# Relative-position attention: the maximum chunks of the next head half a round ahead of the scores, side items spread over the steps

## The chip, the cores and the metric

One core of one Trainium2 chip runs the whole program in one launch. The metric is the device time of one execution in microseconds (us); lower is better. Of the 4.2 ms, about 1.95 ms are the attention loop that the change touches.

## The reference, cut to what matters

The program is a two-layer transformer block sequence on 2 x 2048 tokens of width 256. Only the first attention matters here: 16 heads of 16 columns, 2 batches, so 32 (batch, head) pairs, with relative positions clipped to 20:

```python
idx = jnp.clip(pos[None, :] - pos[:, None], -MAX_REL, MAX_REL) + MAX_REL
rk2, rv2 = rel_k[idx], rel_v[idx]
attn1 = jnp.einsum('bhqd,bhkd->bhqk', q, k)
attn2 = jnp.einsum('bhqd,qkd->bhqk', q, rk2)
attn = jax.nn.softmax((attn1 + attn2) / scale, axis=-1)
w1 = jnp.einsum('bhqk,bhkd->bhqd', attn, v)
w2 = jnp.einsum('bhqk,qkd->bhqd', attn, rv2)
out = (w1 + w2).transpose(0, 2, 1, 3).reshape(B, S, E) @ Wo.T + bo
```

The softmax is guarded: the largest score of each query is subtracted before the exponential. Outside a band of some 166 queries around each key tile the relative term is a constant per side and is folded into the keys; inside it is added by hand.

## The kernel before, in words

`attention` (line 322) holds keys on the partitions and queries on the free axis. The loop runs 8 passes (`Fori`, one register per engine); a pass unrolls 4 heads `u`; a head has 32 **steps**, 2 halves of 1024 queries times 16 key tiles `kt` of 128 keys. `attention_plan` (line 295) lists the 128 steps of a pass. Heads 0 and 2 are called even here, 1 and 3 odd.

Two heads are under way at once. In step `f` the kernel works on

- the **scores** of this head: PE multiplies 128 x 1024 scores into one of two PSUM tiles (`scores`, line 556; it runs one step ahead, so step `f` issues the scores of `f+1`), DVE adds the band where the key tile has one (`add_band`, line 861), ACT takes the exponential (line 714) and copies its window for the relative values (line 678), PE multiplies by the values two steps at a time (`value_products`, line 591);
- the **maximum chunks** of the next head: PE multiplies the same kind of scores again, without the guard, in two chunks `c` of 512 queries into a ring of three PSUM banks (`maximum_chunk`, line 579), DVE adds the band where there is one (`add_chunk_band`, line 815) and takes the running maximum (`chunk_maximum`, line 827; the first key tile of a half is a copy). After a half POOL reduces over the partitions (line 767) and makes two guard rows (lines 795, 797), which SP copies into the next head's stack at step 8 of a half (`guard`, line 428);
- in some odd steps a side **item** (`item_products`, line 607), which takes a bank of the same ring: in even heads 11 band items (`BAND_ITEMS`, 16 columns of the band each, the last one 6) for the next pair of heads, in odd heads 4 value items (`VALUE_ITEMS`, relative values of the previous pair). ACT copies an item out of the ring a step later (`copy_item`, line 682).

Every engine's order is written out by hand. PE, step `f`: scores of `f+1`; chunk 0; in even steps the value products of `f-2` and `f-1`; chunk 1; the item if the step has one. DVE, step `f`: band of chunk 0; band of the scores `f+1`; maximum of chunk 0; band of chunk 1; maximum of chunk 1. A bank of the ring may be written again when its user three places earlier has been read: by DVE's maximum for a chunk, by ACT's copy for an item (`ring_order`, line 308, `wait_until_read`, line 571). The ring's length over two heads must be a multiple of three, so an odd head leaves one place unused.

A key tile `kt` has a band from query 128 kt - 19 to 128 kt + 146. In the first half key tiles 0 to 8 have one, in the second 7 to 15: 18 of the 32 steps of a head. By widths they are 6 of 166, 2 of 147 and 1 of 19 queries in each half for the scores; for the chunks key tiles 0 to 4 touch chunk 0 and 3 to 8 chunk 1 in the first half (3 and 4 touch both, with 147 and 19 queries), and mirror-wise in the second: 7 to 12 chunk 0, 11 to 15 chunk 1. A matmul is cut in two where the key tile's own first query lies inside it (`segments`, line 279).

SP issues all DMAs in the order of the steps: at step 2 of a half the stores of the half before, and in the first half also the next stack; at step 8 the guard rows; at the step of the last band item it waits for that item and reloads `qband` (12 DMAs); at the step of the last value item it waits for ACT's copy of it and stores the relative values (8 DMAs).

Of the kernel before, what the change touches and what calls it, by code (L numbers as in the profile page):

```python
# [22 lines left out]
CH = 512  # L23
NCH = T // CH
CPB = S // CH
KT = S // P
# [227 lines left out]
KS = NPT * HD  # L254
# [20 lines left out]
def half_window(half, kt):  # L275
    return window(half * HALF, (half + 1) * HALF, kt)


def segments(a, b, step, kt):

    out = []
    for q0 in range(a, b, step):
        cut = min(max(P * kt, q0), q0 + step)
        out += [(c, d, early) for c, d, early in ((q0, cut, 0), (cut, q0 + step, 1)) if d > c]
    return out
# [4 lines left out]
VG = P // 4  # L290
VALUE_ITEMS = [("value", w, w + WV) for w in range(0, VG, WV)]
REL_OUT = 2 * 4 * 16


def attention_plan():

    steps = []
    for u in range(HEADS):  # L300
        todo = VALUE_ITEMS if u % 2 else BAND_ITEMS
        for s in range(STEPS):
            item = todo[s // 2] if s % 2 and s // 2 < len(todo) else None
            steps.append((u, s // KT, s % KT, item))
    return steps


def ring_order(plan):


    order = []
    for f, (u, half, kt, item) in enumerate(plan):
        order += [("chunk", 2 * f), ("chunk", 2 * f + 1)]
        if item is not None:
            order.append(("item", sum(st[3] is not None for st in plan[:f])))
        elif half == 0 and kt == 9 and u % 2:
            order.append(("unused", u))
    assert len(order) % NRING == 0
    return order


def attention(nc, t, scratch, tables, outs):
# [6 lines left out]
    with ExitStack() as ctx:  # L329
# [28 lines left out]
        again_rdy, again_added, again_read = sem("again_rdy"), sem("again_added"), sem("again_read")  # L358
# [6 lines left out]
        plan = attention_plan()  # L365
        NS = len(plan)
        NW = sum(half_window(s // KT, s % KT) is not None for s in range(STEPS))
        chunks = [(half, kt, c) for half in range(2) for kt in range(KT) for c in range(2)]
        NC = len(chunks)

        def chunk_window(half, kt, c):
# [13 lines left out]
        def chunk_ring(f, c):  # L385
            return ring[place["chunk", 2 * f + c] % NRING]
# [4 lines left out]
        def user_before(op):  # L391

            n = place[op] - NRING
            while n >= 0 and order[n][0] == "unused":
                n -= NRING
            return order[n] if n >= 0 else ("chunk", order[n][1] - 2 * NS)

        def items_before(f):

            return sum(st[3] is not None for st in plan[:f])  # L400
# [16 lines left out]
        with nc.Block() as block:  # L417
            @block.sync
            def _(sp):
# [79 lines left out]
                sp.wait_ge(qband_in, QBAND_INC * (2 + NH // 2) + ONE)  # L499
                sp.wait_ge(rel_out, REL_OUT * (1 + NH // 2) + ONE)  # L500

            def scores_of(out, a, b, u, kt, rows):
                for c, d, early in segments(a, b, CH, kt):
                    mm = nc.tensor.matmul(out[:, c - a:d - a], k[early][u][0:rows, kt * P:(kt + 1) * P],  # L504
                                          q[u][0:rows, c:d], start=True, stop=True)
                return mm

            def band_products(acc, w0, w1):
                for w in range(w0, w1):
                    mm = nc.tensor.matmul(  # L510
                        acc[:, (w - w0) * 2 * KT:(w - w0 + 1) * 2 * KT].rearrange("p (h t) -> p h t", h=2),
                        ktab[0 if w < PAD else 1][:, W - 1 - w:W - 1 - w + P],
                        qband[:, :, w:w + (KT - 1) * P + 1:P], start=True, stop=True)
                return mm
# [21 lines left out]
            def _(pe):  # L536
# [9 lines left out]
                for n, (half, kt, c) in enumerate(chunks):  # L546
# [6 lines left out]
                    a = half * HALF + c * CH  # L553
# [16 lines left out]
                with pe.Fori(0, NH // HEADS) as j:  # L570
                    def wait_until_read(op):

                        kind, n = user_before(op)
                        if kind == "chunk":
                            pe.wait_ge(again_read, j * 2 * NS + NC + n + 1 + ONE)
                        else:
                            pe.wait_ge(item_act, j * ITEMS + NB + n + 1 + ONE)

                    def maximum_chunk(f, c):

                        u, half, kt = plan[f][:3]
                        nxt = (u + 1) % HEADS
                        if half == 0 and kt == 0 and c == 0:

                            pe.wait_ge(stack_in[nxt], (j * STACK_INC + (STACK_INC * 2 if nxt == 0 else STACK_INC)) + ONE)

                        wait_until_read(("chunk", 2 * f + c))
                        a = half * HALF + c * CH
                        scores_of(chunk_ring(f, c), a, a + CH, nxt, kt, KS).then_inc(again_rdy, 1)

                    def value_products(f):

                        u, half, kt = plan[f][:3]
                        if kt == 0:

                            pe.wait_ge(o_read, j * 2 * HEADS + 2 * u + half + ONE)
                            pe.wait_ge(v_rdy, j * HEADS + u + 1 + ONE)
                        pe.wait_ge(exp_done, j * NS + f + 1 + ONE)
                        for a, b, early in segments(half * HALF, (half + 1) * HALF, QG, kt):
                            a, b = a - half * HALF, b - half * HALF  # L600
                            g = a // QG
                            mm = nc.tensor.matmul(oacc[g * VC:(g + 1) * VC, a - g * QG:b - g * QG],  # L602
                                                  v[u % 2][:, early, kt * VC:(kt + 1) * VC], prob[f % NPROB][:, a:b],
                                                  start=(kt == 0), stop=(kt == KT - 1), skip_group_check=True)
                        mm.then_inc(pv_done, 1)

                    def item_products(f):
                        u, _, _, item = plan[f]
                        kind, w0, w1 = item
                        n = items_before(f)  # L610

                        wait_until_read(("item", n))
                        if kind == "band":
                            if w0 == 0:
                                pe.wait_ge(qband_in, j * 2 * QBAND_INC + QBAND_INC * (2 + u // 2) + ONE)
                            mm = band_products(item_ring(n), w0, w1)
                        else:
                            if item == VALUE_ITEMS[0]:

                                pe.wait_ge(window_rdy, j * HEADS * NW + (u // 2) * 2 * NW + ONE)  # L620
                            mm = value_band_products(item_ring(n), w0, w1, (u // 2 + 1) % 2)
                        mm.then_inc(item_rdy, 1)

                    for f, st in enumerate(plan):
                        scores(f + 1, j)
                        maximum_chunk(f, 0)
                        if f and f % 2 == 0:
                            value_products(f - 2)
                            value_products(f - 1)
                        maximum_chunk(f, 1)  # L630
                        if st[3]:
                            item_products(f)
                    value_products(NS - 2)
                    value_products(NS - 1)
# [13 lines left out]
            def _(act):  # L648
# [15 lines left out]
                with act.Fori(0, NH // HEADS) as j:  # L664
# [17 lines left out]
                    def copy_item(f):  # L682
# [9 lines left out]
                        else:  # L692
                            if item == VALUE_ITEMS[0]:

                                act.wait_ge(rel_out, j * 2 * REL_OUT + REL_OUT * (u // 2) + ONE)
                            copy_values(item_ring(n), w0, w1, j * ITEMS + NB + n + 1)
# [27 lines left out]
                passes = NH // HEADS  # L724
                act.wait_ge(rel_out, 2 * REL_OUT * passes + ONE)
                for n, (_, w0, w1) in enumerate(VALUE_ITEMS):
# [84 lines left out]
            def _(dve):  # L811
# [15 lines left out]
                def chunk_maximum(acc, chunk, added, before, reduced=None):  # L827


                    half, kt, c = chunk  # L830
                    if added is not None:
                        dve.wait_ge(again_added, added + ONE)
                    here = kmax[half][:, c * CH:(c + 1) * CH]
                    if kt == 0:

                        if reduced is not None:
                            dve.wait_ge(all_max, reduced + ONE)
                        nc.vector.tensor_copy(here, acc[:]).then_inc(again_read, 1)
                    else:

                        dve.wait_ge(again_read, before + ONE)
                        nc.vector.tensor_tensor(here, here, acc[:], ALU.max).then_inc(again_read, 1)  # L842
# [30 lines left out]
                with dve.Fori(0, NH // HEADS) as j:  # L873
                    for f, (u, half, kt, item) in enumerate(plan):
                        nxt = u + 1
# [1603 lines left out]
```

## Time and profile before

| | |
|---|---|
| median of 3 runs | 4175.95 us (4172.15 to 4180.11) |
| the profiled execution | 4175.81 us, span of the trace 4173.8 us, so 2.0 us lie around it |
| PE matmul busy | 3523.6 us (84%) |
| DVE busy | 2729.2 us (65%) |
| ACT busy | 2081.0 us (50%) |
| mean granted TensorE clock | 0.917 |
| line 842, maximum of a chunk | 1980 of 683 ns, 1302.0 us |
| line 870, band of the scores | 577 of 310 ns, 178.8 us |
| line 824, band of a chunk | 726 of 285 ns, 206.7 us |
| line 714, exponential | 1024 of 1024 ns, 1038.0 us |

Shares of the whole span mix stages, and within the attention loop they mix steps with and without bands and items. An instruction's busy time overlaps the next one's on the same engine, so the prediction counts from start to start. Each pass repeats the one before it almost to the nanosecond, so one pass stands for all.

### The profile page before, as it was taken

To read this page: it belongs to the slowest core of one execution; us is meant where nothing else is said; L and a number is where in the kernel's file an instruction comes from. 1 tells how busy PE (TensorE), PEld (TensorE's weight loads), DVE (VectorE), ACT (ScalarE), POOL (GpSimd) and SP (SyncE) were. 2 spreads that over 40 slices of the span, in tenths; PEclk is the share of its full clock that TensorE was granted. 3 is DMA by queue.
4 is the path that set the end of the run, shared out by engine and by line. 5 is a ranking of instruction groups with operands and counts; after the bars stand their busy time and mean duration, and the time that the engine had idled before them with its cause. 6 is when DMAs were issued, how large, how long until landed. Compare 5 with 4: busy or idle time off the path is not lost. (4 is left out here: it accounts for less than half of the span.)

```text
span 4173.8 us, 90504 instructions
## 1 busy us (share of the span) xinstructions
PE 3523.6 (84%) x30380; PEld 2239.3 (54%) x30380; DVE 2729.2 (65%) x5190; ACT 2081.0 (50%) x3040; POOL 826.1 (20%) x497
## 2 busy tenths in 40 slices
PE   7589999999999999999974659986978972899990
PEld 4244444444444444444441348855766642799990
DVE  6578788887878888787862634453326763457773
ACT  6266666666666666666640222222225531346661
POOL 0423222222322222232220000000000000523436
PEclk9599999999999999999996679998999995999995
DMA  6411111111111111111115020100000003236654
GB/s 215 131 56 38 27 33 40 30 37 40 37 28 33 40 29 38 40 38 28 33 44 166 0 68 23 27 0 21 0 26 1 1 0 105 97 125 226 231 197 125
DMA packets 188843, 258.29 MB, mean 62 GB/s; under 512 B 72186, under 2 KB 147930, under 8 KB 182618
## 3 DMA queue, kind: packets, MB, share of 16 engines
q1 hardware_dynamic: 170989, 174.17, 14.2%
q0 software_dynamic: 17376, 78.13, 5.3%
q8 instruction: 253, 4.15, 0.4%
q14 instruction: 225, 1.84, 0.1%
HBM read 196.73 MB, written 68.29 MB: 63 GB/s over the span
## 5 line engine op out<-in xcount | busy, mean ns | idle before, releaser
L842 DVE TENSOR_TENSOR att_kmax<-att_kmax,ring 128x512 f32<-128x512 f32 x1980 | 1302.0, 683 | 194.4 <-PE ring L504 181.5
L714 ACT ACTIVATE att_prob<-score 128x1024 f32<-128x1024 f32 x1024 | 1038.0, 1024 | 581.3 <-DVE score L870 361.4
L504 PE MATMUL ring<-att_q,att_k 96*128 96x512 bf16 (+3 forms) x2508 | 773.7, 360 | 47.0 <-DVE att_kmax L842 26.9
L504 PE MATMUL score<-att_q,att_k 128*128 128x512 bf16 (+3 forms) x2434 | 629.3, 353 | 45.6 <-issue 29.2
L602 PE MATMUL oacc<-att_prob,att_v 128*32 128x256 f32 (+1 forms) x8704 | 559.2, 377 | 0.0
L504 PEld LDWEIGHTS ring<-att_q,att_k 96*128 96x128 bf16 x2508 | 234.6, 98 | 470.9 <-DVE att_kmax L842 238.3
L602 PEld LDWEIGHTS oacc<-att_prob,att_v 128*32 128x32 f32 x8704 | 266.8, 109 | 273.3 <-issue 172.4
L767 POOL PARTITION_ALL_REDUCE att_allmax<-att_kmax x66 | 214.2, 3245 | 987.8 <-DVE att_kmax L842 981.9
L1985 POOL DMA_INDIRECT slots<-moe_xtok,places x64 | 64.1, 1002 | 1426.3 <-ACT moe_xtok L2172 1407.1
L504 PEld LDWEIGHTS score<-att_q,att_k 128*128 128x128 bf16 x2434 | 218.3, 101 | 212.2 <-ACT att_prob L714 47.5
L824 DVE TENSOR_TENSOR ring<-ring,att_band 128x147 f32<-128x147 f32 (+2 forms) x726 | 206.7, 285 | 150.0 <-PE ring L504 119.9
L510 PE MATMUL ring<-att_qband,ktab 96*128 96x32 bf16 x2822 | 192.5, 235 | 40.7 <-DMA att_qband<-q_parts 26.8
L510 PEld LDWEIGHTS ring<-att_qband,ktab 96*128 96x128 bf16 x2822 | 162.7, 115 | 106.9 <-DVE att_kmax L842 62.5
L795 POOL TENSOR_TENSOR att_ghi<-att_allmax,att_nothing 1x1024 bf16<-1x1024 f32 x64 | 120.5, 1882 | 463.8 <-issue 463.8
L2208 DVE TENSOR_TENSOR moe_wl<-moe_raw,moe_wh 128x2048 fp32r<-128x2048 f32 x80 | 140.6, 1759 | 104.0 <-ACT moe_wh L2125 104.0
L870 DVE TENSOR_TENSOR score<-score,att_band 128x166 f32<-128x166 f32 (+2 forms) x577 | 178.8, 310 | 29.7 <-PE ring L504 18.8
L678 ACT ACTIVATE att_pwin<-att_prob 128x166 f32<-128x166 f32 (+2 forms) x576 | 181.7, 317 | 0.0
L521 PE MATMUL ring<-att_pwin,vtab 128*16 128x32 f32 (+1 forms) x5644 | 137.2, 232 | 13.5 <-DVE att_kmax L842 8.7
L2125 ACT ACTIVATE moe_wh<-moe_raw 128x2048 fp32r<-128x2048 f32 x80 | 118.4, 1482 | 55.2 <-DMA moe_raw<-in_experts_down 44.9
L521 PEld LDWEIGHTS ring<-att_pwin,vtab 128*16 128x16 f32 x5644 | 126.1, 103 | 31.5 <-DVE att_kmax L842 21.9
L797 POOL TENSOR_TENSOR att_glo<-att_allmax,att_ghi 1x1024 bf16<-1x1024 f32 x64 | 136.2, 2128 | 5.0
L1512 DVE TENSOR_SCALAR lk_em<-lk_ek 128x1024 f32<-128x1024 f32 x32 | 22.2, 695 | 163.1 <-ACT lk_ek L1489 163.1
(268 smaller groups left out, 6457.7 us busy)
## 6 DMA issues: line engine op xcount, KB each, us to landing
att_qband<-q_parts SPq DMA_DIRECT2D x216, 64.0 KB, 2.2
att_q<-q_parts SPq DMA_DIRECT2D x216, 64.0 KB, 2.2
att_k<-k_late SPq DMA_DIRECT2D x216, 64.0 KB, 2.2
att_k<-k_early SPq DMA_DIRECT2D x216, 64.0 KB, 2.2
slots<-in_blank SPq DMA_DIRECT2D x1, 9984.0 KB, 33.8
moe_xg<-slots SPq DMA_DIRECT2D x39, 256.0 KB, 2.9
results<-moe_y SPq DMA_DIRECT2D x39, 256.0 KB, 2.2
ffn_wb<-router_rows SPq DMA_DIRECT2D x64, 128.0 KB, 3.3
```

What stands on the lines that cost most here:

```text
L504: mm = nc.tensor.matmul(out[:, c - a:d - a], k[early][u][0:rows, kt * P:(kt + 1) * P], q[u][0:rows, c:d], start=True, stop=True)
L510: mm = nc.tensor.matmul(acc[:, (w - w0) * 2 * KT:(w - w0 + 1) * 2 * KT].rearrange("p (h t) -> p h t", h=2), ktab[0 if w < PAD else 1][:, W ...
L521: return nc.tensor.matmul(cols.rearrange("p (h t) -> p h t", h=2)[:, :, t0:t1], vtab[:, w, :], win[:, :, t0 + first:t1 + first, w], start= ...
L602: mm = nc.tensor.matmul(oacc[g * VC:(g + 1) * VC, a - g * QG:b - g * QG], v[u % 2][:, early, kt * VC:(kt + 1) * VC], prob[f % NPROB][:, a: ...
L678: nc.scalar.activation(pwin[u // 2][:, u % 2, kt, w0:w0 + q1 - q0], prob[f % NPROB][:, q0 - half * HALF:q1 - half * HALF], ACT.Copy).then_ ...
L714: nc.scalar.activation(prob[f % NPROB][:], score[f % 2][:], ACT.Exp, scale=0.25).then_inc(exp_done, 1)
L767: nc.gpsimd.partition_all_reduce(allmax[:], kmax[n % 2][:], P, RMAX).then_inc(all_max, 1)
L797: nc.gpsimd.tensor_tensor(glo[:], allmax[0:1, :], ghi[:], ALU.subtract).then_inc(glo_rdy, 1)
L824: nc.vector.tensor_tensor(o, o, band_of(pair, hd, kt, w0, w0 + q1 - q0), ALU.add).then_inc(again_added, 1)
L842: nc.vector.tensor_tensor(here, here, acc[:], ALU.max).then_inc(again_read, 1)
L870: nc.vector.tensor_tensor(o, o, band_of(u // 2, u % 2, kt, w0, w0 + q1 - q0), ALU.add).then_inc(band_added, 1)
L2208: nc.vector.tensor_tensor(wl[i][:, a:b, :], src[:, a:b, :], wh[i][:, a:b, :].bitcast(F32), ALU.subtract).then_inc(wl_rdy, 1)
```

## The change

The key tiles of the maximum chunks are walked from tile 8 on: step `n` of a half takes key tile (n + 8) mod 16 for the chunks, while the scores still take key tile `n`. The copy that starts a half's maximum moves with it. So the chunks have their bands in steps 8 to 15 and 0 of the first half, and in steps 15 and 0 to 7 of the second. The items move from steps 1, 3, 5, ... to a list: the 11 of an even head to 1, 3, 7, 9, 13, 15, 19, 21, 23, 27, 29, the 4 of an odd head to 1, 3, 7, 9. The unused place of the ring moves from step 9 to step 11. SP's two waits on a last item move with the items (steps 21 to 29 and 7 to 9). The chunks before the loop are walked in the same turned order.

```diff
+ITEM_STEPS = [1, 3, 7, 9, 13, 15, 19, 21, 23, 27, 29]
+TURNED = KT // 2
 def attention_plan():
         for s in range(STEPS):
-            item = todo[s // 2] if s % 2 and s // 2 < len(todo) else None
+            steps_of = ITEM_STEPS[:len(todo)] if u % 2 else ITEM_STEPS
+            item = todo[steps_of.index(s)] if s in steps_of else None
 def ring_order(plan):
-        elif half == 0 and kt == 9 and u % 2:
+        elif half == 0 and kt == 11 and u % 2:
             order.append(("unused", u))
 def attention(nc, t, scratch, tables, outs):
-        chunks = [(half, kt, c) for half in range(2) for kt in range(KT) for c in range(2)]
+        chunks = [(half, (n + TURNED) % KT, c) for half in range(2) for n in range(KT) for c in range(2)]
                     def maximum_chunk(f, c):
-                        scores_of(chunk_ring(f, c), a, a + CH, nxt, kt, KS).then_inc(again_rdy, 1)
+                        scores_of(chunk_ring(f, c), a, a + CH, nxt, (kt + TURNED) % KT, KS).then_inc(again_rdy, 1)
                 def chunk_maximum(acc, chunk, added, before, reduced=None):
-                    if kt == 0:
+                    if kt == TURNED:
                         if reduced is not None:
                             dve.wait_ge(all_max, reduced + ONE)
```

## Rows read from the trace of the kernel before

**Rows 1.** Timeline of POOL, the reductions that end heads (start, length, engine, line)

```profile
1071.14 3.25 POOL L767 PARTITION_ALL_REDUCE att_allmax<-att_kmax  x1 [11.34 <-DVE att_kmax L842]
...
1131.28 3.25 POOL L767 PARTITION_ALL_REDUCE att_allmax<-att_kmax  x1 [14.88 <-DVE att_kmax L842]
...
1189.37 3.25 POOL L767 PARTITION_ALL_REDUCE att_allmax<-att_kmax  x1 [10.59 <-DVE att_kmax L842]
```

**Rows 2.** Busy time by stretch: length, then PE, PEld, DVE, ACT, POOL, granted clock

```profile
1154.00:1171.00 17.00, 16.96 (x144) 6.77 (x145) 14.86 (x24) 11.51 (x13) 3.25 (x1) 1.00 0.09 18
...
1175.00:1187.00 12.00, 11.39 (x106) 5.06 (x102) 11.86 (x31) 8.69 (x15) 3.70 (x2) 1.00 0.01 1
```

**Rows 3.** Timeline of PE, odd head: value products six pairs of steps apart

```profile
1154.36 1.07 PE L602 MATMUL oacc<-att_prob,att_v 128*32 128x256 f32 x16
...
1171.40 1.07 PE L602 MATMUL oacc<-att_prob,att_v 128*32 128x256 f32 x16
```

**Rows 4.** Timeline of PE, even head: band items (L510), two value products (L602)

```profile
1069.55 1.07 PE L602 MATMUL oacc<-att_prob,att_v 128*32 128x256 f32 x18
...
1072.73 1.09 PE L510 MATMUL ring<-att_qband,ktab 96*128 96x32 bf16 x16 [0.28 <-DVE att_kmax L838]
...
1076.60 1.09 PE L510 MATMUL ring<-att_qband,ktab 96*128 96x32 bf16 x16
...
1080.82 1.10 PE L510 MATMUL ring<-att_qband,ktab 96*128 96x32 bf16 x16 [0.27 <-DVE att_kmax L842]
...
1085.08 1.08 PE L510 MATMUL ring<-att_qband,ktab 96*128 96x32 bf16 x16 [0.28 <-DVE att_kmax L842]
...
1089.15 1.09 PE L510 MATMUL ring<-att_qband,ktab 96*128 96x32 bf16 x16
...
1090.83 1.07 PE L602 MATMUL oacc<-att_prob,att_v 128*32 128x256 f32 x16
...
1093.00 1.08 PE L510 MATMUL ring<-att_qband,ktab 96*128 96x32 bf16 x16
```

**Rows 5.** Timeline of PE, odd head: value items (L521), the value product behind the last

```profile
1132.86 2.02 PE L521 MATMUL ring<-att_pwin,vtab 128*16 128x32 f32 x80 [0.28 <-DVE att_kmax L838]
...
1137.79 2.03 PE L521 MATMUL ring<-att_pwin,vtab 128*16 128x32 f32 x86
...
1148.34 2.01 PE L521 MATMUL ring<-att_pwin,vtab 128*16 128x32 f32 x80 [0.28 <-DVE att_kmax L842]
...
1151.04 1.08 PE L602 MATMUL oacc<-att_prob,att_v 128*32 128x256 f32 x18
```

**Rows 6.** Timeline of DVE, steps 25 to 29 of an odd head, all with both bands

```profile
1176.65 0.33 DVE L824 TENSOR_TENSOR ring<-ring,att_band 128x166 f32<-128x166 f32 x1
1176.89 0.33 DVE L870 TENSOR_TENSOR score<-score,att_band 128x166 f32<-128x166 f32 x1
1177.13 1.27 DVE L842 TENSOR_TENSOR att_kmax<-att_kmax,ring 128x512 f32<-128x512 f32 x2
1178.32 0.33 DVE L824 TENSOR_TENSOR ring<-ring,att_band 128x166 f32<-128x166 f32 x1
...
1181.05 0.17 DVE L824 TENSOR_TENSOR ring<-ring,att_band 128x19 f32<-128x19 f32 x1
1181.26 0.69 DVE L842 TENSOR_TENSOR att_kmax<-att_kmax,ring 128x512 f32<-128x512 f32 x1
...
1182.78 0.31 DVE L824 TENSOR_TENSOR ring<-ring,att_band 128x147 f32<-128x147 f32 x1
1183.12 0.69 DVE L842 TENSOR_TENSOR att_kmax<-att_kmax,ring 128x512 f32<-128x512 f32 x1
1183.73 0.33 DVE L870 TENSOR_TENSOR score<-score,att_band 128x166 f32<-128x166 f32 x1
```

**Rows 7.** Timeline of PE, first instruction of a pass

```profile
1192.13 1.03 PE L504 MATMUL score<-att_q,att_k 128*128 128x128 bf16 x3 [4.24 <-issue]
```

**Rows 8.** Timeline of SP's queue, odd head: stores of the value items, guard row behind them

```profile
1150.99 6.10 SPq L460 DMA_DIRECT2D band_sums<-att_rel  x8
1157.20 0.56 SPq L432 DMA_DIRECT2D att_q<-att_ghi  x1
```

## The prediction

> **What bounds the kernel now.** The chain that ended last covers only the tail of the program, so I cut the attention loop into heads, and heads into stretches. The reductions on POOL come 60.14 us apart over an even head and 58.09 us over an odd one [rows 1]; 16 of each make up the loop, but for the ends of its passes. The busy times by stretch then show two kinds of steps [rows 2]. Where there are neither bands nor items, PE is busy for all but 0.04 of 17.00 us and DVE is not. Where every step has both bands, DVE is busy 11.86 of 12.00 us and PE waits now and then. So the bound changes sides within a head; an even spread could cover one side's work with the other's. PE's plain pair of steps costs 2.84 us (17.04 us for six pairs) [rows 3]. With a band item it costs 3.85 without bands and 3.87 with both; the item therefore costs 1.01 us [rows 4]. A pair with a value item costs 4.93 [rows 5].
>
> DVE's prices, from start to start [rows 6]: a maximum 0.60 (two in 1.19); a score band 0.24; a chunk band 0.24 where the score band of the next step stands between it and its own maximum, but 0.35 where that maximum follows at once (0.34 in the row of 147 columns, 0.36 in those of 166), 0.21 if it is 19 wide. From these, steps 25 to 28 come to 1.67 + 1.67 + 1.87 + 1.88 = 7.09 us; the rows give 7.08. DVE is bound there with nothing left over.
>
> One more thing shows in the items. Item intervals are 3.87, 4.22, 4.26, 4.07 and 3.85 [rows 4]: an item takes the bank of the chunk 1 of the step before, and where that chunk has a band, the item starts 0.35 late (0.21 for 19 columns). And the first item of a head, behind nine DVE-bound steps, starts 3.18 us after the value product, against 2.17 later: DVE is 1.0 us behind and PE pays that once.
>
> **The change, part by part.** No instruction is added or removed; only order changes.
>
> *DVE's steps.* A step with a score band alone now costs 0.24 + 1.19 = 1.43, one with a chunk band 0.35 + 1.19 = 1.54, two chunk bands 1.75. The old pairs cost 3.3 to 3.8 with both bands, 2.38 with none. The turn also loses something: eight chunk-0 bands a head no longer have a score band behind them and cost 0.35 instead of 0.24, up to 0.9 us. PE's pair with half the bands I take as 2.87, between 2.84 and 2.84 + 0.04 by the rows with and without bands; the cut matmuls hide there already.
>
> *Even head, from first item to first value item.* Items 1 to 3, 7 to 9, 27 to 29: 3.87 each, 11.6. Items with one plain pair between (3 to 7, 15 to 19, 23 to 27): 2.87 + 3.87 = 6.74 each, 20.2. Items at 13, 15, 21 and 23 stand behind a banded chunk 1 and pay 0.35: 9 to 13 7.09, the other three 4.22 each, 12.7. Then 29 to the first value item: 6 columns instead of 16, and a 19-wide band in step 0, 2.87 + 3.87 - 0.63 + 0.21 = 6.3. Sum 57.9, against 60.14: 2.2 us gained. DVE has slack in all item pairs (2.9 to 3.4 against 3.85), and the lag of one plain pair (3.1 to 3.3 against 2.87) is worked off in it.
>
> *Odd head.* Items 1, 3, 7, 9: 4.93 + (2.87 + 4.93) + 4.93 = 17.7, and 2.70 to the next value product [rows 5]. The items now end in step 9, and what follows is DVE's: steps 10 to 31 are 22 x 1.19 = 26.2, 14 wide chunk bands 4.9, narrow ones 0.9, score bands 2.3, together 34.3 us, over PE's 11 pairs of 2.87 = 31.6. With 0.1 at the start and 1.8 until the first item of the next head, the head takes 56.6, against 58.09: 1.5 gained. The four value items lie in steps without chunk bands, so this head is evened least.
>
> *The same walk over the old order* gives 60.1 and 58.0 us, so it leaves out under 0.1 us a head.
>
> *Ends of a pass.* PE stands 4.24 us and then runs the first matmuls at half pace (1.03 for a product of about 0.6) [rows 7]; both stay. Head 0's first item gains a 19-wide band ahead of it, 0.2 lost. In head 3 the pass ends with the exponential of step 31, so what DVE saves in the last two steps (3.6 against 3.0) does not count. Per pass: 2.0 + 1.5 + 2.2 + 0.9 = 6.6 us; eight passes 53 us. For frictions of the new order I take off 0.1 us a head, 3 us.
>
> *SP and POOL.* In odd heads the eight stores of 6.10 us leave their place ahead of the guard row [rows 8] and come behind it; in even heads the 12 loads of `qband` move from step 21 to 29, behind the guard and ahead of step 2's stores, and are wanted a whole head later. The bound is nothing to a gain of a few us if a guard row was ever late, and a loss of as much if step 2's stores were; the waits in PE's rows are for maxima and for nothing that SP brings [rows 4, 5], so nothing. POOL's order is the same. DVE's wait for all band items at an odd head's start now comes three steps behind the last item instead of eleven; ACT copies it within one step: nothing, at worst one maximum (0.6) per even head, 10 us. The chunks before the loop are DVE-bound in either order: nothing.
>
> **Sum.** 4175.8 us of the profiled execution (0.1 under the median) less 50: **4126 us**.
>
> By these rows a dependent add starts 0.35 after its band and an unrelated one 0.24 after [rows 6]. The Trainium skill, page "VectorE: DVE Perf Modes", section "The DRAIN you can't avoid", has the next DVE op wait for the pipeline whether or not a semaphore stands between, and the semaphore cost nothing extra. By that rule of the Trainium skill the wait between band and maximum would be free; this case's rows do not agree, and it is a rival below.
>
> **The rivals.**
>
> *Lag at every change of side (slower).* The 1.0 us that a first item pays now could be paid by each item that follows an item-less pair: four in an even head, two in an odd one, six in two heads where I count one at most. Six times 1.0 us in each of 16 pairs of heads are 96 us, against the 53 gained: 43 us slower, about 4219 us. It decides at 53/96 = 0.55 us an item. For it: items do wait for maxima today, 0.27 us idle in the rows [rows 4]. Against: that lag grew over nine steps of 0.25 us excess, one pair brings 0.4 at most. 10%.
>
> *Nothing to speak of.* The loss of 0.9 us at the chunk-0 bands, the 0.35 waits of four items instead of two and half of that lag together eat the gain: within 8 us of 4176. 7%.
>
> *All on PE.* If no item and no chunk waited for DVE, heads would cost 10 x 3.85 + 3.2 + 5 x 2.84 = 55.9 and 4 x 4.93 + 12 x 2.84 = 53.8: 8.5 us less in two heads, 136 us, 4040 us. Against: DVE's 34.3 over 31.6 in the odd head. 4%.
>
> *A dependent add costs no more than another.* Then each wide chunk band ahead of its maximum is 0.11 cheaper: 14 in an odd head, 4 item waits in an even one, 2.0 us, 32 in all: 4094 us. 3%. It is what the Trainium skill's rule of that section would make of the change.
>
> **How the numbers follow.** My case has 76%; its own bounds are 4116 us (no frictions, the plain pair at 2.84 and the chunk band at 0.34) and 4155 us (frictions of 1 us a head). The range of 4088 to 4180 us takes in my case, the dependent add and most of the no-change case; all-on-PE and the lag are left out. A measurement tells 0.2%, some 8 us, from no change. Faster: 0.76 + 0.03 + 0.04 = 0.83; same 0.07; slower 0.10.
>
> **What would show it.** Right: reductions about 57.9 and 56.6 us apart; item intervals near 3.87, 4.22 and 6.74; DVE starts 0.35 between chunk band and maximum, no idle time on DVE from step 10 to 23 of an odd head; the busy count of every line as before. Wrong: intervals over an item-less pair above 7.3 (lag); odd heads near 54 (all on PE); PE waiting for guard rows or for `qband`; DVE waiting for ACT's band copy at an odd head's start.

## The result, and the profile of the changed kernel

The changed kernel takes 4167.16 us (median of 15 runs, 4159.37 to 4171.2) against 4176.06 for the kernel before (15 runs): the ratio is 0.9978, with an interval of 0.997 to 0.9986. That is 9 us faster where 50 were forecast. The profiled execution took 4166.93 us. In the profile every line from the plan on has moved down by 3: L842 is now L845, L870 is L873, L824 is L827, L504 is L507, L510 is L513.

First the timeline of POOL in the kernel after, the reductions that end heads (start, length, engine, line, idle time before):

```profile
1067.22 3.25 POOL L770 PARTITION_ALL_REDUCE att_allmax<-att_kmax  x1 [10.49 <-DVE att_kmax L845]
...
1126.48 3.25 POOL L770 PARTITION_ALL_REDUCE att_allmax<-att_kmax  x1 [15.33 <-DVE att_kmax L845]
...
1184.31 3.25 POOL L770 PARTITION_ALL_REDUCE att_allmax<-att_kmax  x1 [10.53 <-DVE att_kmax L845]
```

An even head takes 59.26 us and an odd one 57.83; before it was 60.14 and 58.09 [rows 1], and the forecast had 57.9 and 56.6. So 0.9 of 2.2 us and 0.3 of 1.5 us came. From the first exponential of a head to that of the next, in the mean of passes 2 to 7, heads 0 to 3 went from 62.87, 58.10, 60.15 and 62.50 us to 62.63, 57.85, 59.25 and 62.58: 1.3 us a pass, not 6.6. Heads 1 and 2 repeat from pass to pass within 0.04 us; head 0 does not. In the kernel before it took 61.4 us in pass 7 and 63.8 in passes 2 and 8. TensorE stands some 4 us at the turn of a pass [rows 7]; behind that its granted clock was at the lower level (0.5, 1.2 GHz) for 3.4 us of the head of 61.4 and for 10.2 and 11.3 us of those of 63.8.

The page's costliest groups show why VectorE's idle time is a poor witness here. Three groups of the kernel before (instructions, busy, mean ns, idle time before them and what ended it):

```profile
L842 DVE TENSOR_TENSOR att_kmax<-att_kmax,ring 128x512 f32<-128x512 f32 x1980 | 1302.0, 683 | 194.4 <-PE ring L504 181.5
...
L824 DVE TENSOR_TENSOR ring<-ring,att_band 128x147 f32<-128x147 f32 (+2 forms) x726 | 206.7, 285 | 150.0 <-PE ring L504 119.9
...
L870 DVE TENSOR_TENSOR score<-score,att_band 128x166 f32<-128x166 f32 (+2 forms) x577 | 178.8, 310 | 29.7 <-PE ring L504 18.8
```

The same three of the kernel after:

```profile
L845 DVE TENSOR_TENSOR att_kmax<-att_kmax,ring 128x512 f32<-128x512 f32 x1980 | 1299.4, 682 | 97.1 <-PE ring L507 75.5
...
L827 DVE TENSOR_TENSOR ring<-ring,att_band 128x166 f32<-128x166 f32 (+2 forms) x726 | 206.9, 285 | 92.0 <-PE ring L507 90.8
...
L873 DVE TENSOR_TENSOR score<-score,att_band 128x166 f32<-128x166 f32 (+2 forms) x577 | 181.2, 314 | 128.4 <-PE ring L507 123.0
```

The idle time ahead of the maxima halved, 97.3 us less; ahead of the score bands 98.7 us came back. These rows book a wait on the instruction that stands first behind it, and the turn put another one there.

**The even head.** Timeline of TensorE in the kernel after: the band items, the first value item at the end:

```profile
1068.80 1.09 PE L513 MATMUL ring<-att_qband,ktab 96*128 96x32 bf16 x16 [0.36 <-DVE att_kmax L841]
...
1072.67 1.09 PE L513 MATMUL ring<-att_qband,ktab 96*128 96x32 bf16 x16
...
1079.54 1.10 PE L513 MATMUL ring<-att_qband,ktab 96*128 96x32 bf16 x16
...
1083.39 1.10 PE L513 MATMUL ring<-att_qband,ktab 96*128 96x32 bf16 x16
...
1090.85 1.09 PE L513 MATMUL ring<-att_qband,ktab 96*128 96x32 bf16 x16 [0.56 <-DVE att_kmax L845]
...
1095.07 1.09 PE L513 MATMUL ring<-att_qband,ktab 96*128 96x32 bf16 x16 [0.29 <-DVE att_kmax L845]
...
1102.11 1.10 PE L513 MATMUL ring<-att_qband,ktab 96*128 96x32 bf16 x16 [0.21 <-DVE att_kmax L845]
...
1106.31 1.10 PE L513 MATMUL ring<-att_qband,ktab 96*128 96x32 bf16 x16 [0.27 <-DVE att_kmax L845]
...
1110.54 1.10 PE L513 MATMUL ring<-att_qband,ktab 96*128 96x32 bf16 x16 [0.29 <-DVE att_kmax L845]
...
1117.41 1.08 PE L513 MATMUL ring<-att_qband,ktab 96*128 96x32 bf16 x16
...
1121.27 0.51 PE L513 MATMUL ring<-att_qband,ktab 96*128 96x32 bf16 x6
...
1128.07 2.00 PE L524 MATMUL ring<-att_pwin,vtab 128*16 128x32 f32 x80 [0.36 <-ACT att_pwin L681]
```

Subtract each start from the next. Behind a pair with an item the intervals are as forecast: 3.87, 3.85, 4.22, 4.20, 4.23, 3.86. Behind a pair without one they are 6.87, 7.46, 7.04, 6.87 and 6.80, against 6.74, 7.09, 6.74, 6.74 and 6.3. The excess of 0.13, 0.37, 0.30, 0.13 and 0.50 us is 1.43, the whole of what the head lacks (59.27 from the first row to the last, 57.9 forecast). In four of the five the item, or a chunk ahead of it, waits for a maximum; the value item's own wait of 0.36 is for ScalarE.

**The odd head.** From the first value item to the value product behind the last, 20.42 us (1128.07 to 1148.49) were taken and 20.4 forecast; the 1.2 us that it lacks lie behind that, in VectorE's run. Timeline of VectorE in the kernel after, from the last value item on:

```profile
1148.60 0.34 DVE L827 TENSOR_TENSOR ring<-ring,att_band 128x166 f32<-128x166 f32 x1 [1.27 <-PE ring L507]
1148.98 0.69 DVE L845 TENSOR_TENSOR att_kmax<-att_kmax,ring 128x512 f32<-128x512 f32 x1
1149.93 0.69 DVE L845 TENSOR_TENSOR att_kmax<-att_kmax,ring 128x512 f32<-128x512 f32 x1 [0.26 <-PE ring L507]
1150.58 0.32 DVE L827 TENSOR_TENSOR ring<-ring,att_band 128x147 f32<-128x147 f32 x1
1150.93 0.69 DVE L845 TENSOR_TENSOR att_kmax<-att_kmax,ring 128x512 f32<-128x512 f32 x1
...
1152.57 0.69 DVE L845 TENSOR_TENSOR att_kmax<-att_kmax,ring 128x512 f32<-128x512 f32 x1
1153.43 0.32 DVE L827 TENSOR_TENSOR ring<-ring,att_band 128x147 f32<-128x147 f32 x1 [0.17 <-PE ring L507]
```

VectorE stands idle for 1.27 us beside TensorE's last item: it could not work ahead into the items' time. Its chain for the rest of the head begins 0.11 us behind the value product (1148.49, 1148.60), as forecast. But two of its chunks then come late: 0.95 us lie between the two maxima of step 10 (1148.98, 1149.93) and 0.86 behind one of step 11 (1152.57, 1153.43), where a maximum costs 0.60. Timeline of TensorE, the same place:

```profile
1148.49 1.07 PE L605 MATMUL oacc<-att_prob,att_v 128*32 128x256 f32 x16
...
1151.68 0.39 PE L507 MATMUL ring<-att_q,att_k 96*128 96x512 bf16 x1 [0.49 <-DVE att_kmax L845]
1152.00 1.07 PE L605 MATMUL oacc<-att_prob,att_v 128*32 128x256 f32 x16
...
1154.84 1.07 PE L605 MATMUL oacc<-att_prob,att_v 128*32 128x256 f32 x16
```

The chunk of step 12 waits 0.49 us for a maximum: the empty place at step 11 leaves the ring one bank short there.

**The first pass.** TensorE's waits between 190 and 310 us of the kernel after (us in total, times, longest):

```profile
PE score L507 <- DMA att_q<-att_glo: 8.2, 1, 8.2
```

In the kernel before it is 5.9. In both, SyncE issues those guard rows from 244.6 us on, behind its wait for the copies of the pad heads (heads 0 to 3 copied behind the last head, so that the loop may read ahead past it). So the chunks ahead of it that the turn made faster gained nothing in the first pass. The wait costs more than its own time: the granted clock was at 0.5 (1.2 GHz) from 241.1 to 254.7 us in the kernel after, from inside the wait to 7.6 us behind it, and from 245.5 to 252.3 in the kernel before.

### The profile page after: what moved, and what is told of

Its sections match the earlier page's. It is cut to its first block and busy times, and to the rows that moved or that the text cites. A ratio compares the mean times of both kernels' runs of the same rounds, so it can differ in the third digit from the quotient of the medians.

```text
span 4164.9 us, 89903 instructions
## 1 busy us (share of the span) xinstructions
PE 3490.4 (84%) x30067; PEld 2237.9 (54%) x30380; DVE 2754.1 (66%) x5190; ACT 2083.8 (50%) x3040; POOL 826.4 (20%) x497
## 5 line engine op out<-in xcount | busy, mean ns | idle before, releaser
L845 DVE TENSOR_TENSOR att_kmax<-att_kmax,ring 128x512 f32<-128x512 f32 x1980 | 1299.4, 682 | 97.1 <-PE ring L507 75.5
L507 PE MATMUL ring<-att_q,att_k 96*128 96x512 bf16 (+3 forms) x2508 | 764.2, 359 | 46.6 <-DVE att_kmax L845 28.2
L507 PE MATMUL score<-att_q,att_k 128*128 128x512 bf16 (+3 forms) x2121 | 557.9, 348 | 60.9 <-issue 38.5
L605 PE MATMUL oacc<-att_prob,att_v 128*32 128x256 f32 (+1 forms) x8704 | 560.6, 377 | 0.0
L507 PEld LDWEIGHTS ring<-att_q,att_k 96*128 96x128 bf16 x2508 | 231.2, 97 | 476.4 <-DVE att_kmax L845 208.0
L507 PEld LDWEIGHTS score<-att_q,att_k 128*128 128x128 bf16 x2434 | 221.9, 101 | 186.7 <-issue 44.1
L827 DVE TENSOR_TENSOR ring<-ring,att_band 128x166 f32<-128x166 f32 (+2 forms) x726 | 206.9, 285 | 92.0 <-PE ring L507 90.8
L873 DVE TENSOR_TENSOR score<-score,att_band 128x166 f32<-128x166 f32 (+2 forms) x577 | 181.2, 314 | 128.4 <-PE ring L507 123.0
L513 PE MATMUL ring<-att_qband,ktab 96*128 96x32 bf16 x2822 | 192.5, 235 | 58.1 <-DMA att_qband<-q_parts 26.4
L513 PEld LDWEIGHTS ring<-att_qband,ktab 96*128 96x128 bf16 x2822 | 162.2, 115 | 121.3 <-DVE att_kmax L845 81.8
L693 ACT ACTIVATE att_band<-ring 128x512 f32<-128x512 f32 (+1 forms) x176 | 100.8, 573 | 64.5 <-PE ring L513 64.5
## 6 DMA issues: line engine op xcount, KB each, us to landing
slots<-in_blank SPq DMA_DIRECT2D x1, 9984.0 KB, 33.8
```

The source lines that it names most:

```text
L513: mm = nc.tensor.matmul(acc[:, (w - w0) * 2 * KT:(w - w0 + 1) * 2 * KT].rearrange("p (h t) -> p h t", h=2), ktab[0 if w < PAD else 1][:, W ...
L827: nc.vector.tensor_tensor(o, o, band_of(pair, hd, kt, w0, w0 + q1 - q0), ALU.add).then_inc(again_added, 1)
L873: nc.vector.tensor_tensor(o, o, band_of(u // 2, u % 2, kt, w0, w0 + q1 - q0), ALU.add).then_inc(band_added, 1)
```

## The experiments

All of them were timed in five rounds beside the kernel before. Head times run from the first exponential of head 2 (even) or head 1 (odd) of a pass to that of the next head, in the mean of passes 2 to 7. (The 60.66 of before_late is a mean with two passes of 61.7; the others take 60.15 to 60.17.)

| kernel | us, median | ratio to before, interval | even head | odd head |
|---|---|---|---|---|
| the change | 4167.16 | 0.9978, 0.997 to 0.9986 | 59.25 | 57.85 |
| turn_only | 4162.33 | 0.9966, 0.9952 to 0.9979 | 58.45 | 58.15 |
| items_only | 4184.98 | 1.0023, 1.0013 to 1.0034 | 60.32 | 58.51 |
| chunk_first | 4208.91 | 1.0083, 1.007 to 1.0097 | 59.85 | 59.67 |
| chunk_between | 4214.16 | 1.0095, 1.008 to 1.0111 | 60.42 | 59.40 |
| place_behind | 4163.41 | 0.997, 0.9959 to 0.9981 | 59.25 | 57.58 |
| pads_early | 4161.67 | 0.9965, 0.9951 to 0.9978 | 59.25 | 57.84 |
| late_wait | 4165.29 | 0.9968, 0.9956 to 0.998 | 59.24 | 57.84 |
| before_late | 4173.73 | 0.9987, 0.9978 to 0.9996 | 60.66 | 58.08 |
| matched | 4130.38 | 0.9896, 0.9881 to 0.9911 | 58.37 | 56.51 |
| odd_apart | 4140.56 | 0.9911, 0.9896 to 0.9926 | 58.38 | 56.85 |
| even_dealt | 4148.85 | 0.9924, 0.991 to 0.9937 | 59.26 | 56.51 |
| even_double | 4142.48 | 0.992, 0.9906 to 0.9934 | 58.95 | 56.52 |
| matched_pads | 4124.66 | 0.9879, 0.9864 to 0.9894 | 58.37 | 56.50 |

**The two halves alone.** turn_only turns the chunks and leaves the items where they were; items_only deals the items and does not turn.

turn_only, the unused place back at step 9:

```diff
-ITEM_STEPS = [1, 3, 7, 9, 13, 15, 19, 21, 23, 27, 29]
+ITEM_STEPS = list(range(1, 23, 2))
```

items_only:

```diff
-TURNED = KT // 2
+TURNED = 0
```

> The turn of the maximum chunks alone, with the items back in steps 1, 3, ... 21 and 1, 3, 5, 7 and the unused place of the ring in step 9. Theory A (an item waits for the maximum of the chunk issued behind the value products, so each pair without an item ahead of an item leaves 0.1 to 0.4 us of DVE's lag to that item): even heads have one run of items, no lag inside it, and take about 58.0 us; odd heads 58.0; together 1.1 us less than the change's 117.1, so 4145 to 4155 us. Rival B (the turn itself is what eats the gain, by the chunk-0 bands that lost their cover, and the spread of the items is what is left of it): 4172 us or more. Rival C (the two parts only work together): near the kernel before, 4176.

> The spread of the items alone, chunks walked from key tile 0 as before. Theory A: every item that now follows a DVE-bound pair without an item pays part of 1.0 us: item 3 to 7 about 8.0 us, 23 to 27 about 7.3, odd heads' 3 to 7 about 9.3; even heads 59.4, odd heads 59.1 us, in all 118.5 for two against 118.2 before: 4176 to 4190 us. Rival B: the spread gains by itself, 4160 us or less. Rival C: near the kernel before, 4176.

The turn alone gains 13 us, more than the whole change, though less than theory A had; both its rivals fell. Dealing alone loses 10, as theory A of items_only had it, but in other heads: the even one is 0.9 us longer than forecast there and the odd one 0.6 shorter. By the heads, the turn takes 1.7 us from an even head and nothing from an odd one; dealing on top of it costs the even head 0.8 and takes 0.3 from the odd one. The even spread, meant as the other half of the gain, is a loss in every even head.

**Another order inside a step.** chunk_first issues a step's second chunk ahead of the value products, chunk_between between the two of them, so that an item's bank has its maximum sooner.

```diff
+                        maximum_chunk(f, 1)
                         if f and f % 2 == 0:
                             value_products(f - 1)
-                        maximum_chunk(f, 1)
```

> The change, and in even steps PE issues chunk 1 ahead of the two value products instead of behind them; the ring stays. Theory A: the maximum of chunk 1 is done long before the item, so items behind a banded chunk 1 no longer wait (intervals 13 to 15 and 19 to 21 fall from 4.22 to about 3.9) and item-less pairs leave less lag (9 to 13 falls from 7.46 to under 7.1); plain pairs pay up to 0.2 us because chunk 1 now waits for the bank of the chunk three earlier. Even heads about 57.9, odd heads 57.6 to 57.9: 4140 to 4158 us. Rival D (the ring of three banks sets the items' waits, whatever the order on PE): intervals of 4.22 stay and the time is 4165 us or more.

> The change, and in even steps PE issues chunk 1 between the two value products. Theory A: items no longer wait behind a banded chunk 1 (4.22 falls to about 3.95), and chunk 1 does not wait for its bank; but PE changes over between value products and scores once more in each pair, about 0.1 us a pair where PE is the bound. Even heads 58.0 to 58.6, odd heads 57.6 to 58: 4150 to 4168 us. Rival D (the ring sets the waits): intervals of 4.22 stay and the time is 4170 us or more.

Both kernels are slower than any other, 42 and 47 us above the change. The items' own waits did what theory A had: from the item of step 13 to that of step 15 it takes 3.78 us in chunk_first and 4.03 in chunk_between, not 4.22. So rival D, by which the ring sets them whatever the order, came true in its time alone. What theory A had too low is the pair without an item: in steps of an odd head whose chunks have no band the value products come 3.27 us apart in chunk_first and 3.09 in chunk_between, against 2.87. The page's groups for chunk_first:

```profile
L507 PE MATMUL ring<-att_q,att_k 96*128 96x512 bf16 (+3 forms) x2508 | 724.4, 358 | 109.0 <-DVE att_kmax L845 93.4
...
L513 PE MATMUL ring<-att_qband,ktab 96*128 96x32 bf16 x2822 | 192.6, 235 | 33.8 <-DMA att_qband<-q_parts 28.1
```

TensorE's idle time ahead of items fell from 58.1 us in the change (26.4 of it for a DMA) to 33.8, and most of what is left is two waits for a DMA, 28.1 us together. But its idle time ahead of chunks rose from 46.6 to 109.0 us, 93.4 of it for maxima: the wait went from the items to the plain chunks, of which there are more. In chunk_between it did not: that idle time is 35.0 us. There the value products themselves take longer:

```profile
L605 PE MATMUL oacc<-att_prob,att_v 128*32 128x256 f32 (+1 forms) x8704 | 662.0, 382 | 0.0
```

In the change they take 560.6 us. The 101 us more are 0.2 for each of 512 pairs, and no wait shows ahead of them.

**The unused place.** place_behind puts the unused ring place of an odd head right behind the item of step 9.

```diff
-        elif half == 0 and kt == 11 and u % 2:
+        if half == 0 and kt == 9 and u % 2:
```

> The change, with the unused ring place of an odd head put behind the item of step 9 and not into step 11. Theory A (the empty place at step 11 leaves a ring two deep, and the chunk of step 12 waits there for a maximum): the stretch from the value item of step 10 to that of step 14 takes 6.1 us and not 6.35, an odd head some 57.6 us and not 57.84, the kernel 4162 to 4166 us, 1 to 5 below the change. Rival (from step 10 on VectorE's own chain sets the odd head, wherever the place lies): the stretch gets shorter by nothing that the head shows, 57.8 us, and the kernel stays at 4165 to 4169.

The stretch took 6.08 us (value products at 1146.63 and 1152.71) against 6.35, the odd head 57.58 against 57.85. Theory A held: the place was worth 0.27 us an odd head.

**Items where VectorE is the bound.** matched deals no items among others. The band items stand in one row around the steps whose chunks have bands, the value items in the steps where VectorE's chain is the longer one; place_behind is in it.

```diff
-ITEM_STEPS = [1, 3, 7, 9, 13, 15, 19, 21, 23, 27, 29]
+BAND_STEPS = [7, 9, 11, 13, 15, 17, 19, 21, 23, 25, 27]
+VALUE_STEPS = [9, 11, 17, 19]
```

> The change, with its band items at steps 7, 9, ... 27 and its value items at steps 9, 11, 17, 19, so that each item's step is followed by one without an item and no item lies in steps 28 to 31, and with the unused place behind the item of step 9. Theory A (an item costs nothing more where VectorE has slack beside it, and the dealt steps cost what they do since the items also stand where VectorE has none): an even head takes 57.6 to 58.4 us, an odd one 56.4 to 57.2, and the kernel 4115 to 4145 us. Rival (every change between a pair with an item and one without costs some 0.15 to 0.4 us, wherever it stands): an even head 59.0 to 59.8, an odd one 57.8 to 58.4, and the kernel 4160 to 4190 us.

4130.38 us: theory A held in all three numbers. Its text speaks of each item's step being followed by one without; that is true of steps, but no pair between two band items is without an item. Timeline of POOL in matched:

```profile
1054.47 3.25 POOL L771 PARTITION_ALL_REDUCE att_allmax<-att_kmax  x1 [13.99 <-DVE att_kmax L846]
...
1112.84 3.25 POOL L771 PARTITION_ALL_REDUCE att_allmax<-att_kmax  x1 [15.80 <-DVE att_kmax L846]
...
1169.33 3.25 POOL L771 PARTITION_ALL_REDUCE att_allmax<-att_kmax  x1 [13.90 <-DVE att_kmax L846]
```

58.37 and 56.49 us: near the 57.9 and 56.6 that had been forecast for the change. Heads 0 to 3 of passes 2 to 7 take 61.13, 56.51, 58.37 and 61.24 us, 6.4 us a pass below the kernel before. Part of head 0's share is the granted clock: in passes 5 to 7 it was at 1.2 GHz for 3.1, 2.7 and 6.1 us of the head, which took 59.8, 59.9 and 60.8 us, and for 7.8 to 9.6 us of heads of 61.5 to 62.4 in the others behind the first.

**Even and odd taken apart.** even_dealt is matched with the band items at the steps of the change; odd_apart is matched with the value items at 11, 15, 19, 23.

> The kernel of items at 7 to 27 and 9 to 19, with the band items back at the steps of the change (1, 3, 7, 9, 13, 15, 19, 21, 23, 27, 29). Theory A (an even head loses by the five single pairs without an item that stand among its items, whatever the odd heads do): an even head takes 59.1 to 59.4 us, an odd one 56.4 to 56.7, and the kernel 4140 to 4150 us. Rival (the even heads of the change were long by what their odd neighbours handed on): an even head 58.2 to 58.6, and the kernel 4128 to 4136.

> The kernel of items at 7 to 27 and 9 to 19, with the four value items at steps 11, 15, 19 and 23 instead of 9, 11, 17 and 19: each behind a pair without an item, all in the steps where VectorE is the bound. Theory A (in an odd head it is the side that counts: TensorE's item is free where VectorE's chain is the longer one): an odd head takes 56.0 to 56.8 us, against 56.51, and the kernel 4118 to 4135. Rival (an item that follows a pair without one pays 0.15 to 0.4 us, wherever it stands): an odd head 57.0 to 57.7, and the kernel 4138 to 4152.

even_dealt: 59.26 and 56.51 us, theory A. An even head loses its 0.9 us by its own dealt items. odd_apart fell between: the odd head's 56.85 is 0.05 past A's end, its 4140.56 in the rival's range. So both have a part, as I read it: the items gain 0.7 us against the 57.58 of place_behind by their place beside VectorE's longer chain, and lose 0.35 against matched by standing apart (two of the four steps differ as well). Timeline of TensorE in odd_apart, the value items:

```profile
1129.57 2.03 PE L525 MATMUL ring<-att_pwin,vtab 128*16 128x32 f32 x80
1137.94 2.02 PE L525 MATMUL ring<-att_pwin,vtab 128*16 128x32 f32 x86 [0.55 <-DVE att_kmax L846]
1146.01 2.02 PE L525 MATMUL ring<-att_pwin,vtab 128*16 128x32 f32 x86 [0.20 <-DVE att_kmax L846]
1154.47 1.74 PE L525 MATMUL ring<-att_pwin,vtab 128*16 128x32 f32 x75 [0.57 <-DVE att_kmax L846]
```

Each item but the first waits for a maximum, 1.3 us together; in matched it is 0.2. Of the 10 us in time, 16 odd heads explain 5.6. Another 4 lie in head 0, and there in the clock: in odd_apart it was at 1.2 GHz for 6.8 to 9.2 us of every head 0 behind the first pass, without the three short stretches of matched.

**Lag, or a price of the change-over.** even_double is matched with band items at 1, 3, 5, 7, 9, 15, 17, 23, 25, 27, 29.

> The kernel of items at 7 to 27 and 9 to 19, with the band items at 1, 3, 5, 7, 9, 15, 17, 23, 25, 27, 29: in place of four single pairs without an item among the items there are two double ones (steps 11 to 14 and 19 to 22), both where chunks have bands. Theory A (what the next item waits for is the time by which VectorE's pairs are longer than TensorE's, and it adds up over the pairs without an item): two double pairs cost as much as four single ones or more, the intervals 9 to 15 and 17 to 23 take 10.5 to 10.9 us, an even head 59.0 to 59.5, as in the kernel that deals them by the change, and the kernel takes 4140 to 4152 us. Rival (each change from a pair without an item to one with an item has its price, 0.15 to 0.4 us, and two changes cost half of four): 10.2 to 10.35 us, an even head 58.4 to 58.8, and the kernel 4130 to 4139.

Timeline of TensorE in even_double, the items around the two gaps:

```profile
1073.37 1.09 PE L514 MATMUL ring<-att_qband,ktab 96*128 96x32 bf16 x16
...
1083.95 1.08 PE L514 MATMUL ring<-att_qband,ktab 96*128 96x32 bf16 x16 [0.55 <-DVE att_kmax L846]
1087.79 1.10 PE L514 MATMUL ring<-att_qband,ktab 96*128 96x32 bf16 x16
...
1098.46 1.10 PE L514 MATMUL ring<-att_qband,ktab 96*128 96x32 bf16 x16 [0.58 <-DVE att_kmax L846]
```

The gaps take 10.58 and 10.67 us, both in theory A's 10.5 to 10.9. The head's 58.95 lies 0.05 below A's range and 0.15 above the rival's, the kernel's 4142.48 in A's. So what is paid is mostly the lag, and it adds up over the pairs.

**The pad heads.** pads_early issues their copies right behind the first loads; late_wait and before_late leave the copies and move SyncE's wait for them into a pass, ahead of the first load that could read them.

pads_early (further down, ahead of the wait, which stays, the same lines are taken out):

```diff
                     load_stack(sp, u, slice(u * HD, (u + 1) * HD))
...
+                for dst in (qs, kh, kl):
+                    sp.dma_start(dst[:, NH * HD:NHP * HD], dst[:, 0:4 * HD]).then_inc(pad_out, 16)
+                sp.dma_start(vs[NH:NHP], vs[0:4]).then_inc(pad_out, 16)
```

late_wait and before_late:

```diff
-                sp.wait_ge(pad_out, 64 + ONE)
                 with sp.Fori(0, NH // HEADS) as j:
...
                             if half == 0:
+                                sp.wait_ge(pad_out, 64 + ONE)
                                 load_values(j, u - 1)
```

> The change, with the copies of the pad heads issued right behind the first loads of the stacks. Nothing else is touched. Theory A (the scores of step 16 of the first pass wait on the guard rows because SyncE's guard stores stand behind the pad copies): TensorE's 8.24 us ahead of step 16 go, or most of them, once, and the kernel takes 4156 to 4161 us. Rival (the guard rows are late by their own source or by the stores themselves): the idle time stays at 7 to 8.3 us and the kernel at 4165 to 4169.

> The change, with SyncE's wait for the copies of the pad heads moved from ahead of the passes into a pass, to the first load that could read such a head; the copies stay where they are. Theory A (the guard rows of step 16 of the first pass are late by that wait alone): TensorE's 8.24 us ahead of step 16 of the first pass fall under 1.5, nothing else moves, and the kernel takes 4157 to 4162 us. Rival (the guard rows stand behind the copies in the DMA queues as well): 5 to 8 us of the idle time stay, 4164 to 4169.

> The kernel before, with the same wait moved in the same way. Theory A (the kernel before pays 5.89 us there): 4168 to 4172 us, and the change gains some 2 us more against this than against the kernel before. Rival: the idle time stays, 4174 to 4178.

Timeline of SyncE's queue in late_wait, the copies and the guard rows behind them:

```profile
210.21 0.93 SPq L468 DMA_DIRECT2D q_parts<-q_parts  x1
...
223.72 0.58 SPq L436 DMA_DIRECT2D att_q<-att_glo  x1
```

And TensorE in late_wait, the first scores that need those rows:

```profile
245.59 1.03 PE L507 MATMUL score<-att_q,att_k 128*128 128x512 bf16 x2 [7.17 <-DMA att_q<-att_glo]
```

The wait alone was not it. The second guard row is issued at 223.72 us and not at 245.23, and TensorE still stands until 245.59: 7.2 of 8.2 us stay, as the rival had it. In before_late 3.9 of 5.9 us stay; its 4173.73 lies just below its rival's range and 1.7 above theory A's, some 2 to 9 us below the kernel before by the interval. With the copies early, the wait is 2.0 us and the kernel 4161.67, 5.5 us below the change. Head 0 of the first pass gets 14.6 us shorter (73.92 to 59.29): 6.2 are the wait, and behind it the granted clock now stays at 2.4 GHz. But the head starts 8.1 us later; POOL's first reduction, ahead of the passes, comes at 203.48 us and not at 196.83. So the copies delay something at their new place too, and the time is 0.7 us above theory A's range.

**The best of both.** matched_pads joins matched and pads_early.

> The kernel of the items at 7 to 27 and at 9 to 19, with the pad copies issued early as well. Theory A (the two are apart: the first pass and all heads): below that kernel by the same 6 to 11 us as the change is by early pads alone. Rival (the first pass waits for its guard rows whatever the pads do): the same time as that kernel within 3 us.

4124.66 us, 5.7 us below matched, 0.3 short of theory A's 6 to 11, and above the rival's 3. It is the fastest: 42.5 us below the change.

## Why the prediction was wrong, step by step

- **Prices of items and bands: right.** Items in a row cost what was forecast, 3.85 to 3.87, and 4.20 to 4.23 behind a banded chunk. In the rows of VectorE above the band of 147 columns starts 0.35 us ahead of its maximum (1150.58, 1150.93), as forecast, and not 0.24 as ahead of an unrelated one [rows 6]. The rival by which that start would be as cheap as an unrelated one fell; the rule of the Trainium skill behind it, page "VectorE: DVE Perf Modes", section "The DRAIN you can't avoid", by which a semaphore there costs nothing extra, does not agree with these rows.
- **"DVE has slack in all item pairs, and the lag of one plain pair is worked off in it": this step failed, in the even head.** The slack is there, but behind the item. An item takes the bank of chunk 1 of the step before, so it waits for that chunk's maximum before its own time begins. What VectorE lags by is paid there, and the slack that follows is idle time: behind the item of step 13 (1090.85) VectorE stood 0.27 and 0.64 us for want of a chunk. The forecast itself had the lag of a pair at 0.23 to 0.43 us; the items paid 0.13 to 0.37 (the value item 0.50, 0.36 of it by ScalarE, which was not followed further). turn_only, matched, even_dealt and even_double show it from four sides: without gaps between the items an even head takes 58.4 us, with the dealt gaps 59.26, whatever stands in the odd heads. So the gaps cost 0.8 to 0.9 of the 1.4 us; where the other 0.5 lies in those kernels was not followed.
- **"This head is evened least": said, and under-sized, in the odd head.** The forecast added VectorE's 34.3 us behind the items and took the start as 0.1. The stretch from that value product to the next head's first item took 37.4 us and not 36.2 (head 1 ahead of the even head above: 1031.40 to 1068.80). The start was 0.11 us and the end 1.86, as forecast; VectorE's run itself took 35.4 us (1031.51 to 1066.94). Of the 1.1 us, 0.35 are the second chunk of step 10, which TensorE issues behind the value products; 0.26 are the chunk of step 12, which is late by the unused place, and are gone in place_behind. The forecast priced neither. The rest is spread over the run, most of it in starts a hundredth or two dearer than their prices.
- **Ends of a pass.** Head 0 lost 0.4 us more than the even head's miss (2.0 forecast, 0.2 measured, 1.3 to 1.4 of it by the items), head 3 nearly what any odd head lost (0.9 forecast, none measured). In the kernel after, a pass's first item stands 5.19 us behind its first score (1187.38, 1192.57), before it was 4.38. Why VectorE's second instruction comes 0.6 us later there stays open.
- **"SP and POOL: nothing": wrong by some 2 us, once.** The guard rows of the first pass were late in the kernel before already, and what the turn saved ahead of them was lost to a longer wait and a longer stretch at 1.2 GHz behind it.
- **The rivals.** Lag at every change of side was the mechanism, at a quarter of its price: 1.43 us in five places of an even head and 0.09 at 3 to 7 of an odd one (7.89 for 7.80) are 0.25 in the mean, not 1.0, under the 0.55 from which it would have turned the sign. Its sign showed too: 7.46 us from the item of step 9 to that of step 13, above 7.3. The time fell near the no-change case, 0.9 us past its 8; that rival had half of the lag eat the gain, and was given 7%.

The sum of 50 us was near that of another kernel, which says nothing for the forecast: matched gains 46, 4 of them by the unused place and some by the clock in head 0.

## What to carry to other kernels

Where two engines take turns as the bound, try the short engine's extra work beside the long engine's stretches, and in a row, as matched has it; an even spread over all steps was no balance here. Before counting slack, ask on which side of the wait it lies: slack that comes behind the instruction which waits for a fresh result works nothing off. And when the first stretch of a program ends on a transfer, look at what is queued ahead of it in the DMA queues, not only at the wait. Before a difference in the total is put down to an edit, see in which heads it lies: some of it was the clock.

## What was not expected of the hardware

The guard rows, 2 KB a transfer, land in a median of 1.7 us in the change. In late_wait they were issued at 223.1 and 223.7 us, some ten us behind four copies on the same queue, and TensorE went on at 245.59: some 20 us for a transfer that no semaphore held back. The trace's packet records show where they were. The two rows are 32 packets of 128 bytes. Of these, 26 began between 224.33 and 225.10 us; the last six began at 244.09 to 244.13 and 244.68 to 244.70, where three unbroken runs of the copies' packets of 32 and 64 KB ended (244.09, 244.11, 244.68). So the late packets stood in line behind the copies' packets, and six of 32 were enough to hold TensorE.
